# Cross-attention and Hadamard feed-forward: the next batch's block products start at chunk 10 instead of 8, and the last token tile's four move into the down phase

**Profile.** How to read it: one execution, slowest core, us unless ns; L and a number is a source line. 1 busy time by engine, 2 the same in 40 slices (tenths; PEclk the granted TensorE clock), 3 DMA queues, 4 the chain that set the end, 5 groups by cost and what they waited for, 6 DMA issues and landing times.

```text
span 623.7 us, 7010 instructions
## 1 busy us (share of the span) xinstructions
PE 570.9 (92%) x2498; PEld 253.6 (41%) x2498; DVE 366.6 (59%) x846; ACT 203.1 (33%) x346; POOL 109.6 (18%) x93
## 2 busy tenths in 40 slices
PE   3796499997779999998999999979999999999997
PEld 1442134443323444433444444434444444444443
DVE  6796838998969938787674048787741022222100
ACT  1864568786453211332222011322240022222000
POOL 2561100333400105450000016430000000000000
PEclk9998779998989999998999999989999999999999
DMA  8998769887710241030004021010012000000000
GB/s 297 305 285 267 185 169 197 189 180 152 193 19 18 52 117 35 17 94 8 1 1 85 35 84 35 8 26 1 1 34 68 34 2 1 0 1 0 18 17 35
DMA packets 91074, 50.92 MB, mean 82 GB/s; under 512 B 69792, under 2 KB 78240, under 8 KB 90528
## 3 DMA queue, kind: packets, MB, share of 16 engines
q1 hardware_dynamic: 82208, 42.09, 27.5%
q10 hardware_dynamic: 8832, 8.39, 4.5%
HBM read 25.30 MB, written 8.39 MB: 54 GB/s over the span
## 4 chain that ended last, share of the span: by engine, by line
PE 52%; DVE 13%; issue 4%; ACT 2%; POOL 0%; ACTq 0%; DVEq 0%
PE ps_d L420 25%; PE ps_u L376 14%; PE ps_g L376 12%; DVE zb L702 2%; DVE hid L818 2%; DVE mb L705 2%; PE ps_x L369 1%; DVE x_sb L765 1%; ACT h_hi L555 1%; ACT zb L512 1%; DVE xamax L735 1%; DVE bn L718 1%; DVE h_lo L825 1%; DVE w2s L830 1%; DVE xsafe L685 0%
## 5 line engine op out<-in xcount | busy, mean ns | idle before, releaser
L376 PE MATMUL ps_g<-zt,w 128*128 128x512 f16 x768 | 179.9, 385 | 8.8 <-DMA w<-wn 7.9
L376 PE MATMUL ps_u<-zt,w 128*128 128x512 f16 x768 | 179.0, 383 | 0.4 <-DVE hid L818 0.4
L420 PE MATMUL ps_d<-w2s,h_hi 128*128 128x512 f16 x512 | 153.5, 381 | 4.5 <-DVE w2s L830 4.1
L376 PEld LDWEIGHTS ps_g<-zt,w 128*128 128x128 f16 x768 | 75.5, 99 | 104.9 <-DMA w<-wn 10.9
L376 PEld LDWEIGHTS ps_u<-zt,w 128*128 128x128 f16 x768 | 75.5, 99 | 94.3 <-issue 4.1
L420 PE MATMUL ps_d<-w2s,h_lo 128*128 128x512 f16 x256 | 97.8, 382 | 0.0
L555 ACT CAST h_hi<-hid 128x512 f16<-128x512 f32 x64 | 39.5, 617 | 174.6 <-DVE hid L818 174.6
L818 DVE SCALAR_TENSOR_TENSOR hid<-hid,hid_sc,ps_u 128x512 f32<-128x512 f32 x64 | 47.6, 744 | 76.1 <-PE ps_u L376 76.0
L548 ACT ACTIVATE hid<-ps_g,silu_sc 128x512 f32<-128x512 f32 x64 | 43.5, 679 | 108.8 <-PE ps_g L376 108.8
L420 PEld LDWEIGHTS ps_d<-w2s,h_hi 128*128 128x128 f16 x512 | 49.6, 98 | 67.6 <-issue 9.6
L765 DVE SCALAR_TENSOR_TENSOR x_sb<-ps_x,coef,x_sb 128x128 f32<-128x128 f32 x256 | 70.0, 343 | 3.1 <-PE ps_x L369 2.8
(11 more groups left out here) (88 smaller groups left out, 360.2 us busy)
## 6 DMA issues: line engine op xcount, KB each, us to landing
ring<-in_L_ffn_W_dram SPq DMA_DIRECT2D x32, 256.0 KB, 3.2
ctx_sb<-in_ctx_dram SPq DMA_DIRECT2D x16, 256.0 KB, 4.0
x_sb<-in_x_dram SPq DMA_DIRECT2D x16, 256.0 KB, 3.5
w<-in_L_ffn_W_dram SPq DMA_DIRECT2D x16, 256.0 KB, 7.4
w_mixed_dram<-h_hi ACTq DMA_DIRECT2D x4, 1024.0 KB, 8.5
out_dram<-x_sb SPq DMA_DIRECT2D x16, 256.0 KB, 2.0
h_lo<-w_mixed_dram ACTq DMA_DIRECT2D x2, 1024.0 KB, 5.6
x_sb<-w_mixed_dram ACTq DMA_DIRECT2D x2, 1024.0 KB, 5.8
```

Of the source, the lines that this page charges most:

```text
L376: last = nc.tensor.matmul(bank, w13[:, w, wt, j * P:(j + 1) * P], zt[:, z, :], start=n == 0, stop=n == 3 * KC - 1)
L420: last = nc.tensor.matmul(ps_d[:, i % 2, :], ht[:, at:at + P], cols(w2s_f16, (2 * c + s) * D, D), start=n == 0, stop=n == 3 * HC - 1)
```

**Starting point.**

| what | value |
|---|---|
| time, median of 3 (range) | 628.89 us (626.14 to 634.21) |
| the profiled execution: its time, its span | 625.52 us, 623.7 us |
| PE busy, DVE busy, ACT busy | 92%, 59%, 33% |
| `L369 PE MATMUL ps_x<-qt_ctx,qt_x` x64, idle before it | 12.7 us, by DVE x_sb L765 |
| `L376 PE MATMUL ps_g<-zt,w` x768, mean of one | 385 ns |
| `L376` of 12 matmuls, beside no wait (from 273.81 us, from 287.46 us) | 2.75 us, 2.75 us |
| window 270 to 310 us (batch 1): PE busy, granted clock | 36.57 us of 40.00, 0.96 |
| window 416 to 452 us (batch 2): PE busy, granted clock | 35.68 us of 36.00, 0.95 |
| windows 310 to 355 us and 452 to 487 us: granted clock | 1.00, 1.00 |
| batch 2: first down matmul; `nm` of tiles 0 to 2 | 454.45 us; 458.72 us |
| batch 2: idle of PE before down tiles 2 and 3 | none |

**Task.**

```python
def reference(x, ctx_2048, L0_ffn_W1, L0_ffn_W2, L0_ffn_W3):
    # x, ctx: (4, 512, 512) float32; W1, W3: (2048, 512); W2: (512, 2048)
    # xattn: both factors rounded to fp8 and back
    #   (x by 1x128 blocks, ctx by 128x128 blocks), then
    #   out = einsum('emk,enk->emn', xq, wq)
    x = x + _L0_xattn_ref(_layernorm(x, axis=-1), ctx_2048)
    # ffn: hidden = silu(x @ W1.T) * (x @ W3.T); hidden = fwht(hidden); out = hidden @ W2.T
    x = x + _L0_ffn_ref(_layernorm(x, axis=-1), L0_ffn_W1, L0_ffn_W2, L0_ffn_W3)
    return x
```

**Change tried.** In batches 1 and 2 the products of the next batch stand in the chunks 10 to 15 of the gate phase (12 products, token tiles 0 to 2). The four of the last token tile stand in the first tile of the down phase, behind its chunks 1, 4, 7 and 10. VectorE adds those four after all `hidden_low` of the batch, then takes the statistics of tile 3, and goes on with `z_offset` as before. Batch 0 stays as it was.

```diff
     FIRST_DOWN_PRODUCTS = {0: (13, 15), 1: (0, 2, 4, 6, 8, 10, 12, 14), 2: (0, 2, 4, 6, 8, 10)}
-    G_FROM = 8
+    G_FROM = 10
+    DOWN_PRODUCTS = {0: (1, 4, 7, 10)}
...
             def down_phase(b):
-                g = 0
+                g, places = (0, FIRST_DOWN_PRODUCTS) if b == 0 else (2 * (HC - G_FROM), DOWN_PRODUCTS)
                 for i in range(TI):
...
-                        if b == 0 and c in FIRST_DOWN_PRODUCTS.get(i, ()):
-                            product(1, g)
+                        if b + 1 < NB and c in places.get(i, ()):
+                            product(b + 1, g)
                             g += 1
                     last.then_inc(down_ready, 1)
-                assert b or g == NG
+                assert b + 1 == NB or g == NG
...
                             if j % 2:
                                 y_stats(b + 1, (j - G_FROM) // 2)
                 if after:
+                    for g in range(2 * (HC - G_FROM), NG):
+                        add_product(b + 1, g)
+                    y_stats(b + 1, TI - 1)
                     for i in range(TI):
                         z_offset(b + 1, i)
```

**Effect.** Run time went down by 1.3%.

| | before | after |
|---|---|---|
| time, median (range) | 628.3 us (626.14 to 634.21, 4 runs) | 618.99 us (616.2 to 624.06, 4 runs) |
| ratio after to before | | 0.987, 95% interval 0.983 to 0.992 |
| the profiled execution: its time, its span | 625.52, 623.7 us | 616.2, 614.4 us |
| idle of PE before `ps_x` (64 products), by DVE `x_sb` | 12.7 us | 5.9 us |

The kernel became 1.3% faster, 9.3 us by the medians; 5.6 us were forecast. The median after lies inside the forecast range (618.5 to 628.5 us), only 0.5 us above its lower end. The 5.9 us of idle time before `ps_x` that are left lie ahead of the gate phase of batch 1.

A forecast was written before the change was run, and what follows sets the result against it. TensorE was taken to bound the kernel from batch 1 on; 10.2 us saved and 4.6 us given back made -5.6 us, so 623.3 us, range 618.5 to 628.5 us.

The forecast's parts named there:

- Main cause: Chunk 9, batches 1 and 2: third product's 3.43 us wait and slower matmuls behind it vanish, saving 5.1 us per batch.
- the 1.5 us put down for both batches: Chunk 9: the 12 matmuls behind the wait take 4.21 instead of 2.75 us; 1.5 us saved per batch.
- VectorE's chain in the down phase: Down phase: moved products' additions and statistics shift everything behind them on VectorE by 6.1 us.
- the first link: Down phase, batch 1: offsets follow about 10.4 us after its first matmul instead of 4.3, 6.1 us later.
- the second: Down phase, batch 1: first store would end 24.5 us after the phase's first matmul instead of 18.4.
- the wait before down tile 2 of batch 1 and its clock: Tile 2 wants its bank at D + 21.6, waits about 3.0 us and loses another 1.6 us at lower clock.
- Batch 2 did not wait: Down phase 2, without context maxima: first store comes at D + 20.7, with 0.9 us to spare.
- The rival that would have made it slower: Chunk 9 or 10: up projection waits for `hidden`, saving nothing, both down phases wait: 634.5 us; no separate chance given.
- The sum: Whole kernel: -10.2 us saved over two batches plus 4.6 us lost in down phase 1 gives -5.6 us.

**Why the prediction was right, and where it missed.**

**Main cause: right, and shown.** The kernel became faster because TensorE no longer stands 3.4 us in chunk 9 of the batches 1 and 2. The prediction said that the third block product waits there for a PSUM buffer that VectorE, just out of quantising, empties late, and that the matmuls behind it then run at a lower clock; with the products from chunk 10 on, 5.1 us a batch would be saved. In the trace after, neither wait is there and the gate phases are 5.0 and 4.8 us shorter, not counting the four products that moved out of each. With the down part of the change alone, products still starting in chunk 8, the wait is 3.44 us again in both batches and the kernel takes 629.17 us beside 629.08 us: the start chunk is all of the gain. With the products from chunk 9 on, the third product starts 0.3 us late, and the kernel takes 619.05 us.

The 0.1 and 0.3 us missing can be read from the traces. By the matmuls' starts, the wait and the slow matmuls had cost 5.2 us in batch 1 and, with fewer slow ones, 5.05 us in batch 2. Of this 0.24 us a batch was not saved. While VectorE quantises, its `hidden` instructions come 5.3 us apart, where the 24 matmuls of a chunk take 5.2 us. So after the change the up projections of the chunks 8 and 9 each start 0.12 us later than the matmuls ahead of them allow: in batch 1 `hidden` of chunk 7 ends at 277.83 us (277.09 + 0.74) and the up projection of chunk 9 starts at 277.89 us, not at 275.18 + 12 x 0.216 = 277.77. Before, a product stood ahead of the one and the long wait ahead of the other, so nothing was lost by it there. The slow matmuls of batch 2, which cost about 1.3 us and not the 1.5 us put down for both batches, are in the timeline of PE before the change (twelve at full clock are recorded as 2.75 us):

```profile
416.72 4.01 PE L376 MATMUL ps_u<-zt,w 128*128 128x512 f16 x12
```

**VectorE's chain in the down phase: the first link right, the second mis-sized.** The four moved products were to put the offsets of the second normalisation at 10.4 us after the start of the down phase instead of 4.3. They stand there to the tenth (324.52 us, with the start at 314.16). From there to the first store, which frees the bank for down tile 2, the prediction took the 13.4 us of batch 1 in the trace before (325.40 to 338.78). After the change it is 12.0 us. The difference is one wait of ScalarE for the first transpose of z, here in the trace before, in batch 1 and in batch 2 (timeline of ScalarE, idle in the bracket):

```profile
332.83 0.81 ACT L524 ACTIVATE zb<-x_sb,nm,rs 128x512 f32<-128x512 f32 x1 [4.27 <-DMA zt<-hid]
464.71 0.81 ACT L524 ACTIVATE zb<-x_sb,nm,rs 128x512 f32<-128x512 f32 x1 [2.82 <-DMA zt<-hid]
```

and after, in batch 1:

```profile
330.57 0.81 ACT L525 ACTIVATE zb<-x_sb,nm,rs 128x512 f32<-128x512 f32 x1 [2.88 <-DMA zt<-hid]
```

In the six traces this wait of batch 1 is 4.27 us once, 3.14 us once (with another 0.27 us) and 2.8 to 2.9 us four times. The prediction had carried over a late transpose, although batch 2 of the same trace held the usual one: 9.6 us from its offsets (458.72) to its first store (468.28), which with the 2.4 us of the maxima makes the 12.0 us measured. Of the transposes in general: from issue to landing they take 3.1 to 3.4 us as a rule, and in batch 1 of that trace up to 4.7 us (median of the four 3.8). A late one (4.5 to 5.0 us) is seen in four of the other five traces too, the one after the change among them, but in batch 2, where it did not lengthen this wait. Why a transpose comes late is open, and so is whether the change has a part in it: each kernel has one trace, and the only one with a late transpose at this place in batch 1 is that of the unchanged kernel.

**So the term that missed is the wait before down tile 2 of batch 1 and its clock.** Down tile 2 needs the bank that the first store empties. Forecast were 3.0 us of waiting (2.9 by the prediction's own figures, 24.5 - 21.6) and 1.6 us of slow matmuls, 4.6 us in all. The down phase 1 lost 1.6 us: 1.41 us idle and the rest the drain of the matmuls before and the start after it, with no matmul slowed. The shorter chain halved the wait, and behind the shorter wait the clock stayed at 1.00. That a longer wait at that place does cost the clock is shown by the kernel with 2.4 us more work on VectorE there: it waited 3.75 us and then ran nine matmuls mostly at half clock, down phase 47.9 us instead of 43.9. Whether a wait of 3.0 us, the one forecast, would have cost the clock no run shows. Batch 2 did not wait, as forecast: its first store ended at 20.7 us after the start of its down phase (464.95 us, with the start at 444.26), the figure of the prediction, 0.9 us ahead of tile 2.

**The rival that would have made it slower came only as a trace.** It had VectorE's lateness return in chunk 9 or 10 as a wait of the up projection for `hidden`, which would save nothing. In chunk 9 there are the 0.12 us told above. In chunk 10 there is none: `hidden` of chunk 8 ended at 281.24 us, 2.0 us before the up projection of chunk 10 started (283.29 us). The longer waits of the up projection for `hidden`, 0.4 us in two places, are the same before and after the change.

**The sum.** Forecast were 10.2 us gained and 4.6 given back. In the two touched batches it was 9.8 and 1.6, 8.2 us net. The other 1.1 us between the two traces lie ahead of batch 1, where the programs are the same and the traces scatter by 8 us, so they are not the change's. The whole-time difference of 9.3 us, interval 5 to 11 us by the ratio, is in line with 8.2. The direction and the main term were foreseen; that the net gain was forecast too small comes from the one term above.

The clock is told in the rows by the matmuls' starts: mostly 0.43 us apart (the level of 1.2 GHz) behind the waits of 3.4 and 3.75 us, 0.216 us (the level of 2.4 GHz) behind that of 1.41 us. The granted clock was 0.55 from 282.80 to 286.50 us before the change, behind the wait of 3.43 us, 0.53 in the 3.64 us behind the wait of 3.75 us, and 1.00 behind that of 1.41 us. The Trainium skill, "TensorE: Matmul & The Clock Gate", section "What's actually happening", says that the default state is throttled, at half rate, and that activity releases it. The traces agree as far as they go: behind the wait of 3.75 us nine matmuls went by before the full rate was back. The Trainium skill gives, in section "Wait — 56ns, not 53.3ns?" of the same page, 426.7 and 215.7 ns between starts at 512 columns. The traces agree with both figures.

The Trainium skill calls the queue of VectorE strictly in order ("TensorE: Matmul & The Clock Gate", section "Architectural detail: the array is 16× 32×32, not 1× 128×128"). This trace agrees: with the first down result complete in its bank at about 325.4 us (an estimate: the start, 314.16 us, plus 52 matmuls of 0.216 us), the store that empties it began at 336.52 us, behind the last low halves of z and four maxima that no one was waiting for. With that store put ahead of the maxima and nothing else changed, the 1.6 us were gone: down phase 1 took 42.3 us, and the kernel 616.65 us, 0.983 of the time before.

**What to carry to other kernels.**

When TensorE waits for a buffer that another engine empties, look at what that engine, in its program order, still has ahead of the emptying: here two chunks' delay of filler work took 9.8 us of waits and slow matmuls away, since VectorE had just come out of a busy stretch, and gave 1.6 us back through the work pushed out at the other end. A delay of one chunk did as well (258.1 us in the two batches beside 258.7), so try the smallest delay first. Work moved behind a phase moves everything behind it on the same engine: follow that chain to the next instruction that frees a bank, and put it ahead of work that nobody needs yet. A duration with a DMA in it should be taken from several instances of the trace before it is carried into a sum: a wait of 4.3 us and one of 2.8 us for the same transpose stood in the same trace, and the 1.4 us between them are the difference between the forecast and the measured wait of TensorE.

**What was not expected of the hardware.**

A wait of 1.41 us of TensorE slowed no matmul behind it, and one of 3.75 us at the same instruction cost 1.7 us more in slow matmuls. So the price of a wait was not proportional to its length here: 2.4 us of added VectorE work became 4.0 us of time. The transposes of z land 3.1 to 3.4 us after their issue as a rule, but in five of the six traces at least one of the eight of the batches 1 and 2 took 4.5 to 5.0 us; beside that of the trace before (4.7 us), the DMA view shows no other transfer than a fetch of instructions of 0.02 MB.
